# Expert layer with transposed halves in two buffers, thirty warming matmuls, and the second val evicted ahead of the first maximum

**Profile.** The page is one execution under the profiler, slowest core; times in us unless marked ns, Lnnn a source line. Parts: engine busy times, 40 slices in busy tenths (PEclk is TensorE's granted clock), DMA queues, the critical chain, the costliest instruction groups (busy, mean ns, idle before and its releaser), DMA issues.

```text
span 306.7 us, 5303 instructions
## 1 busy us (share of the span) xinstructions
PE 290.6 (95%) x1422; PEld 141.3 (46%) x1437; DVE 255.6 (83%) x422; ACT 225.2 (73%) x311; POOL 234.6 (76%) x258
## 2 busy tenths in 40 slices
PE   1889999999999999999999999999999999999994
PEld 1445555544544545444334444444444444444453
DVE  5679977879979885799989899998898889887972
ACT  6949687767968756777997797777866886776650
POOL 3454863789888868957678799999889887977862
PEclk9979999999999999999999999999999999999998
DMA  7796787988886997213153635865444433543142
GB/s 251 245 316 208 293 292 275 385 249 260 229 189 138 246 261 315 88 60 87 37 100 71 118 74 120 126 150 98 110 114 109 88 73 79 120 86 87 52 103 106
DMA packets 58886, 49.10 MB, mean 160 GB/s; under 512 B 51119, under 2 KB 51119, under 8 KB 56560
## 3 DMA queue, kind: packets, MB, share of 16 engines
q1 hardware_dynamic: 54304, 35.43, 45.0%
q0 software_dynamic: 4560, 13.40, 12.8%
HBM read 28.35 MB, written 10.00 MB: 125 GB/s over the span
## 4 chain that ended last, share of the span: by engine, by line
PE 79%; DVE 7%; DMA 6%; issue 3%; ACT 2%; POOL 1%; DVEq 0%; ACTq 0%; POOLq 0%
PE banks L627 24%; PE banks L717 17%; PE banks L708 17%; PE banks L729 17%; DMA tern<-h_sb 5%; PE banks L634 2%; PE banks L602 1%; DMA xg<-in_x,gather_at 1%; PE banks L748 1%; DVE bn L1119 1%; POOL w_both L484 1%; DVE h_sb L1134 1%; DVE gu_sb L1138 1%; ACT turned L873 1%; DMA tok<-in_itok_BxS 1%
## 5 line engine op out<-in xcount | busy, mean ns | idle before, releaser
L627 PE MATMUL banks<-w_both,turned 128*128 x348 | 81.5, 383 | 1.4 <-ACT turned L873 0.8
L484 POOL TENSOR_TENSOR w_both<-raw 128x1024 f32<-128x1024 f32 (+1 forms) x32 | 75.0, 2343 | 6.7 <-DVE raw L1236 5.6
L953 ACT ACTIVATE w_both<-w_both,magic,raw 128x1024 f32 (+1 forms) x31 | 38.3, 1234 | 30.9 <-DVE raw L1253 30.9
L717 PE MATMUL banks<-tern,raw 128*128 128x512 bf16 x255 | 60.3, 379 | 0.7 <-DVE raw L1228 0.7
L708 PE MATMUL banks<-tern,raw 128*128 128x512 bf16 x251 | 59.9, 379 | 0.7 <-DVE raw L1236 0.4
L729 PE MATMUL banks<-tern,xg 128*128 128x512 bf16 x232 | 55.6, 379 | 0.5
L627 PEld LDWEIGHTS banks<-w_both,turned 128*128 128x128 f16 x348 | 34.3, 99 | 39.4 <-issue 5.3
L1228 DVE SCALAR_TENSOR_TENSOR raw<-banks,raw 128x1024 f32<-128x1024 f32 x32 | 41.0, 1280 | 8.0 <-issue 7.2
L1236 DVE SCALAR_TENSOR_TENSOR raw<-banks,raw 128x1024 f32<-128x1024 f32 x32 | 40.9, 1277 | 3.7 <-PE banks L717 3.7
L1243 DVE TENSOR_REDUCE raw<-w_both 128x1 f32<-128x1024 f32 (+1 forms) x32 | 38.8, 1211 | 4.0 <-POOL w_both L484 3.6
L717 PEld LDWEIGHTS banks<-tern,raw 128*128 (+1 forms) x256 | 24.9, 98 | 31.3 <-DVE raw L1228 1.6
(11 more groups left out here) (139 smaller groups left out, 412.5 us busy)
## 6 DMA issues: line engine op xcount, KB each, us to landing
raw<-in_ctx SPq DMA_DIRECT2D x4, 1024.0 KB, 6.8
raw<-in_L_ffn_gate_w SPq DMA_DIRECT2D x4, 1024.0 KB, 6.0
raw<-in_L_ffn_val_w SPq DMA_DIRECT2D x4, 1024.0 KB, 6.5
raw<-in_L_ffn_out_w SPq DMA_DIRECT2D x4, 1024.0 KB, 5.9
raw<-x_low SPq DMA_DIRECT2D x8, 257.5 KB, 3.8
raw<-x_high SPq DMA_DIRECT2D x8, 257.5 KB, 3.3
raw<-in_L_ffn_gate_b SPq DMA_DIRECT2D x1, 1024.0 KB, 8.2
raw<-in_L_ffn_val_b SPq DMA_DIRECT2D x1, 1024.0 KB, 9.6
```

The source lines that it names most:

```text
L484: nc.gpsimd.tensor_tensor(z[:, t % 2, 2 * D * c:2 * D * c + width], g_sb[:, c, 0:width], v_sb[:, c, 0:width], ALU.mult).then_inc(z_made, 1)
L627: last = nc.tensor.matmul(acc[:, :], a[:, k * P:(k + 1) * P], flat(w[:, bass.ds(e4 + k, 1), :]), start=(k == 0 and i == 0), stop=(k == KD ...
L717: last = nc.tensor.matmul(ring[pair][:, b, :], flat(xiT[:, bass.ds(t % 2, 1), k, :]), tern[:, G + k * HC + 2 * c + b, :], start=(k == 0), ...
L953: nc.scalar.activation(zq[:, a:b], flat(z[:, bass.ds(t % 2, 1), a:b]), ACT.Identity, scale=flat(sc[:, bass.ds(t, 1), 12:13]), bias=magic[: ...
```

**Old kernel.**

- time, median of 3: 308.0 us (307.81 to 308.88)
- profiled execution: 308.44 us, span 306.7 us
- TensorE (PE) busy: 290.6 us, 95% of the span
- VectorE (DVE) busy: 255.6 us, 83%
- ScalarE (ACT) busy: 225.2 us, 73%
- GpSimd (POOL) busy: 234.6 us, 76%
- first product of the expert stage starts: 17.59 us
- first gate of the FFN starts: 131.5 us
- chain that ended last, by engine: PE 79%, DVE 7%, DMA 6%, issue 3%, ACT 2%, POOL 1%

**Computes.**

```python
x = x + tanh(g_xattn[0]) * experts(layernorm(x), token_ids, ctx)      # 4 experts, each 512 x 512
x = x + tanh(g_ffn[0]) * ffn(layernorm(x))
# x: (4, 512, 512) f32, 2048 tokens of 512

def experts(h, ids, W):                 # one expert per token, by its id
    e = min(clip(ids, 0, 24999) // 6250, 3)
    return (silu(h @ W[e].T) * (h @ W[e].T)) @ W[e].T

def bit_linear(x, w, b):
    gamma_x = max(abs(x), axis=-1)               # per token
    x_dq = round(x * 127 / gamma_x) * gamma_x / 127
    gamma_w = mean(abs(w))
    w_dq = clip(round(w / gamma_w), -1, 1) * gamma_w
    return x_dq @ w_dq.T + b

def ffn(x):                             # 512 -> 2048 -> 512
    return bit_linear(silu(bit_linear(x, gate_w, gate_b)) * bit_linear(x, val_w, val_b), out_w, out_b)
```

**Change tried.** The halves of h get a second buffer, in a free part of `tern`, with a semaphore for each; `h_hi(j)` waits for the transpose of unit j-2 in place of unit j-1. The late sums of slot 7 on ScalarE go ahead of `h_hi(9)`. `WARM` goes from 20 to 30. On VectorE `padding_before` goes from behind `unit_stats(0)` to ahead of `w_low(0)`. In every tile of the FFN `pre_val(t, 1)` goes ahead of `z_max(t, 0)`, and in tiles 2 to 13 ahead of `x_scales` too. GpSimd waits for its eight constants a little earlier.

```diff
-    WARM = 20
+    WARM = 30
...
-        h16 = h_sb[:, :].bitcast(f16)
+        h16 = tern[:, 2 * G + 14:2 * G + 16, :].rearrange("p g d -> p (g d)").bitcast(f16), h_sb[:, :].bitcast(f16)
...
+        def h16_of(j):
+            return h16[(j - H_DMA[0]) % 2]
...
-                sp.dma_start_transpose(hT_dma[:, j % 2, :, :].rearrange("p i (k m) -> p (i k) m", m=P), h16).then_inc(h_turned, 16)
+                sp.dma_start_transpose(hT_dma[:, j % 2, :, :].rearrange("p i (k m) -> p (i k) m", m=P), h16_of(j)).then_inc(*h_turn_of(j))
...
             def h_hi(j):
                 if j in H_DMA:
                     act.wait_ge(h_made, j + 1)
-                    if j == H_DMA[0]:
-                        act.wait_ge(hT_done, j)
-                    else:
-                        act.wait_ge(h_turned, 16 * (j - H_DMA[0]))
-                    nc.scalar.activation(h16[:, 0:D], hT_ps[:, :], ACT.Copy, scale=H_SCALE).then_inc(hThi_made, 1)
+                    if j == H_DMA[0] + 1:
+                        act.wait_ge(hT_done, H_DMA[0])
+                    elif j > H_DMA[0] + 1:
+                        act.wait_ge(*h_turned_to(j - 2))
+                    nc.scalar.activation(h16_of(j)[:, 0:D], hT_ps[:, :], ACT.Copy, scale=H_SCALE).then_inc(hThi_made, 1)
...
+                late_sums = sums[j > 1:]
+                if j + 2 == H_DMA[0]:
+                    for p in late_sums:
+                        sum_abs(p)
+                    late_sums = ()
                 if j + 2 in H_DMA:
                     h_hi(j + 2)
...
-                for p in sums[j > 1:]:
+                for p in late_sums:
                     sum_abs(p)
...
+            padding_before()
             w_low(0)
             w_low(1)
             unit_stats(0)
-            padding_before()
             norm(0)
...
                 pre_gate(t, 1)
                 if t == 3:
                     finish(0)
+                pre_val(t, 1)
                 if 2 <= t < TILES - 2:
                     x_scales(t + 2)
-                if 1 <= t < TILES - 1:
-                    z_max(t, 0)
-                pre_val(t, 1)
                 if t == 0:
                     x_max(3)
+                if t < TILES - 1:
                     z_max(t, 0)
+                if t == 0:
                     x_gamma(3)
                     x_scales(3)
```

More of the change, by code:

```diff
@@ L219, in gated_block @@
         wlo_pool, w_scaled, w_copied = sem("wlo_pool"), sem("w_scaled"), sem("w_copied")
-        h_turned, hTlo_half = sem("h_turned"), sem("hTlo_half")
+        h_turned, hTlo_half = [sem(f"h_turned{n}") for n in range(2)], sem("hTlo_half")
         h_half, hT_half, hThi_half = sem("h_half"), sem("hT_half"), sem("hThi_half")
@@ L242, in gated_block, with h_turn_of, h_turned_to @@
         o_last = sem("o_last")
+        def h_turn_of(j):
+            return h_turned[(j - H_DMA[0]) % 2], 16
+        def h_turned_to(j):
+            return h_turned[(j - H_DMA[0]) % 2], 16 * ((j - H_DMA[0]) // 2 + 1)
         block = ctx.enter_context(nc.Block(no_gpsimd_drain=True))
@@ L380, in _ @@
             pool.wait_ge(consts_made, 3)
+            pool.wait_ge(consts32, 8)
             nc.gpsimd.tensor_copy(ident16[:, :], ident32[:, :]).then_inc(consts16, 1)
@@ L485, in z_pair @@
                                         v_sb[:, c, 0:width], ALU.mult).then_inc(z_made, 1)
-            pool.wait_ge(consts32, 8)
             pool.wait_ge(gather_ready, 1)
@@ L656, in slot @@
                     if isinstance(j, int) and j in H_DMA:
-                        low_made = (h_turned, 16 * (j - H_DMA[0] + 1))
+                        low_made = h_turned_to(j)
                         pe.wait_ge(*low_made)
@@ L1105, in norm @@
                 elif j == H_DMA[-1] + 2:
-                    dve.wait_ge(h_turned, 16 * len(H_DMA))
+                    for j_last in H_DMA[-2:]:
+                        dve.wait_ge(*h_turned_to(j_last))
                 if j == 0:
@@ L1132, in h_low @@
                 dve.wait_ge(hThi_made, j + 1)
-                hi, lo = (h16[:, 0:D], h16[:, D:2 * D]) if j in H_DMA else hT_of(j)
+                hi, lo = (h16_of(j)[:, 0:D], h16_of(j)[:, D:2 * D]) if j in H_DMA else hT_of(j)
                 v.scalar_tensor_tensor(lo, hT_ps[:, :], H_SCALE, hi, ALU.mult, ALU.subtract).then_inc(hTlo_made, 1)
```

**Estimate beforehand.** TensorE is busy for 95% of the span, so time can only come from its waits or lower clock; start 1.3, padding 0.1, transposes 1.8 and FFN 0.2 sum to 3.4 us, so 304.6 us, range 303.3 to 306.4.

**After the run.** Change in run time: -0.42%.

| | before | changed |
|---|---|---|
| time, median of 20 executions each | 308.57 us (307.27 to 312.06) | 307.07 us (305.83 to 310.64) |
| ratio | | 0.9958, 95% interval 0.9942 to 0.9974 |
| profiled execution | 308.44 us, span 306.7 us | 306.82 us, span 305.1 us |
| first product of the expert stage | 17.59 us | 17.75 us |
| transposes of slot 7 begin (`turn_gu`) | 59.65 us | 58.17 us |

The kernel is faster by 0.4%, 1.3 us by the ratio, where 3.4 us were forecast; 307.07 us lies above the range of 303.3 to 306.4 us. The chance of 0.87 was given to faster by over 0.5%; 0.4% falls in the class that was given 0.09. Averages of single executions further down leave out three disturbed ones, one each of the changed kernel, of the buffers alone and of 40 warming matmuls; their mean granted clocks were 0.988, 0.991 and 0.988.

What follows compares the result with a forecast made beforehand.

Steps and rivals of the forecast that it cites:

- The warming: Kernel start: ten more warming matmuls end near 16.6 us, close most of the gap before the clock drop; 1.3 of 1.9 us.
- The padding work: Kernel start: earlier padding work gives at most 0.2 us, as longer warming occupies TensorE meanwhile; 0.1 us counted.
- The transposes: From 59.65 to 95.33 us: second buffer overlaps h's transposes with making the halves; 1.8 of 1.9 us counted.
- The FFN: FFN tile 2: the gate's 0.42 us wait for the second val can shrink, the next, 0.66 us, cannot; 0.2 us.
- the trade that was forecast: FFN tile 2: gate waits 0.42 us for second val; next wait, 0.66 us, depends on VectorE's unchanged work; 0.2 us.
- The danger named: FFN: second val's eviction waits, VectorE's slack runs out, 13 tiles grow some 0.4 us each: 309.8 us; chance of slower 0.04.

**Why the prediction was right in direction and wrong in size.**

The main cause of the measured gain is the second buffer for the halves of h. Alone, with the late sums moved for it, it brings the kernel to 0.9950 (0.9920 to 0.9981) of the time before; the whole change reaches 0.9958 (0.9942 to 0.9974). The longer warming, which the prediction counted as a gain of 1.3 us, saves nothing and by all signs costs: with 20, 30 and 40 warming matmuls and all else of the change kept, the ratios are 0.9928 (0.9902 to 0.9955), 0.9958 and 1.0008 (0.9980 to 1.0037). The new order in the FFN gives 0.4 us in the traces.

**The warming: the step that failed.** The prediction read in the one trace of before that the granted clock fell to 0.57 between 18 and 22 us and that eight product matmuls took 3.03 us, put the cost at 1.9 us and counted 1.3 us as returned by ten more warming matmuls. The drop lasted 3.4 us at half the clock, which can cost 1.7 us at most, and it is not in every execution. A drop of that size leaves a mean granted clock of 0.9945 over 306.7 us, and of 55 executions of the kernel before in the experiments 21 had a mean under 0.996. (The profiled one has 0.991, as the clock is at half once more behind 304.9 us, where TensorE is done. Of the other executions only the mean is on record, so that their drops lie at the start too is an assumption.) Those 21 took 309.57 us on average, the other 34 took 308.28 us. So an execution with a drop is 1.3 us longer, which is 0.5 us on the average of all, and that is about all that doing away with every drop could return. With the two buffers alone and 20 warming matmuls the profiled execution had no drop at all and its first product started at 17.67 us, as early as with 30 in the changed kernel (17.75 us).

The other side of the step is the end of the warming, whose price the prediction put at nothing. It placed this end at 16.6 us, from the pace in one trace, and even that lies behind 16.18 us, where TensorE began to turn h in the trace of before. The matmuls go from 0.43 to 0.22 us apiece at a moment that differs between executions, 11.4 us in the trace of before and 14.0 us in that of the kernel before with the start's part of the change alone (thirty warming matmuls, and the padding work and a wait of GpSimd moved ahead). So thirty of them end at 17.0 us in the trace of the changed kernel and at 17.8 us with the start alone, while the first half of h is there near 15.6 us. What ends behind h delays everything after it. Among the executions with a mean clock of 0.996 or more, which have no drop to gain from, the start alone took 309.19 us against 308.28 us: a loss of 0.9 us. The changed kernel took 307.00 us with 30 warming matmuls, 306.34 us with 20 and 308.94 us with 40. Of all executions on record, whatever else was changed, a mean under 0.996 had 27 of 79 with 20 warming matmuls, 10 of 53 with 30 and 1 of 12 with 40. So more warming may make the drop rarer; from 20 to 30 that would be worth 0.2 us on average, and these numbers don't settle it.

The Trainium skill, in "TensorE: Matmul & The Clock Gate", section "Part 1: The HAM clock gate", says of the matmuls at the lower clock at a kernel's start that the same kernel measures 6, 11 or 14 of them. The traces agree: by their pace of 0.43 us they were 7 in the execution of before and 13 in that of the start alone.

**The padding work: real, but hidden in this change.** The prediction gave 0.1 us to the earlier padding work on VectorE. With 20 warming matmuls the first product starts at 17.04 us with the padding and the wait of GpSimd moved, and at 17.67 us without them, 0.6 us later. The traces of the two split this in halves: VectorE had the first gathered rows at 13.28 against 13.61 us, which the padding does not explain, and from there to the making of h passed 1.89 against 2.19 us, which is the padding out of the way. With 30 warming matmuls TensorE is busy beyond that moment and nothing of it shows.

**The transposes: right mechanism, size near, in part by luck.** The prediction said that each unit's transpose ran in series with the making of the next unit's halves, up to 7.1 us for a slot of 5.63 us, and counted 1.8 us for letting them overlap, 1.4 us of its full 1.9 us between slots 7 and 13 and 0.5 us behind them. The second buffer alone measured 1.5 us by its ratio (0.0050 of 308.6 us), where the interval reaches from 0.6 to 2.5 us, and 1.7 us among the executions with a mean clock of 0.996 or more (306.59 against 308.28 us). In its trace the gain lies otherwise: 0.5 us from slot 7 to slot 13 (35.2 against 35.7 us, where 34.3 us would be without any wait) and 0.8 us from there to slot 18 (34.9 against 35.7 us). With the whole change and 20 warming matmuls the first stretch took 34.7 us; in the changed kernel as it stands 36.8 us, longer than before.

What is missing are waits for a transpose itself: 0.4 us for one of 7.07 us in the trace of the buffers alone, and 1.5 us for the first in that of the changed kernel. A first transpose of 6.3 us also stood in the trace of the start alone, with a single buffer, so the second buffer does not make it. The traces show what goes with it: whether the 1 MB load of out weights ahead of it is still under way. Where that load had landed, the first transpose took 3.1 to 3.2 us (three traces, load issued 5.0 to 6.3 us ahead of the transpose); where the two overlapped by 0.4 us, in the trace of before, it took 4.1 us; where the load was issued only 2.0 to 2.6 us ahead, it took 6.2 to 6.4 us and the load 6.9 to 7.8 us in place of 4.6 to 5.0 us (three traces, all with 30 warming matmuls). With the last three weight loads cut to an eighth, the wait for the first transpose went away, and another of 1.3 us came further on; the ratio was 0.9922 (0.9892 to 0.9952). The later long transposes, and why the load was issued anywhere from 58.6 to 64.0 us in the eight traces, stay open.

**The FFN: right, a little low.** The prediction gave 0.2 us to the earlier eviction of the second val. From the last transposes ahead of the first gate to the end passed 175.2 to 175.3 us in the four traces with the old order (the kernel before and the changed kernel with the order put back among them) and 174.8 to 174.9 us in the four with the new one. That is 0.4 us. Of it 0.26 us are the trade that was forecast: the wait of 0.42 us went down to a gap of 0.11 us and the next went up from 0.66 to 0.94 us, and from the gate ahead of both (147.87 us before, 146.66 us after) to the val behind them (157.85 and 156.38 us) pass 9.98 and 9.72 us. The rest lies further on, such as a gap of 0.22 or 0.23 us between 177 and 183 us in the three other traces with the old order, which is 0.06 us in the changed kernel's. By whole times the share is not resolved: with the old order the changed kernel took 0.9972 (0.9941 to 1.0003) of the time before, against 0.9958. The danger named, that VectorE's slack runs out and 13 tiles grow, did not come.

In sum, without a drop of the clock: about +0.9 us from the start, -1.7 us from the buffers, -0.3 to -0.4 us from the order, against -1.3 us measured for the whole (307.00 against 308.28 us).

**What to carry to other kernels.**

A feature of a single trace that hangs on the granted clock is worth its cost times the share of executions that show it; look at the mean clock of all executions before counting it. Work that only keeps an engine warm is free until the real input arrives and delays everything after, so its length is set against the latest end it can have, not the one in the trace. A serial chain through one buffer, set against the length of the slot that it must fit, was the better guide here: its 1.8 us lie within the 0.6 to 2.5 us measured, though the gain fell on other slots than it said. A transpose's own time is no constant in such a sum: the same one took 3.1 us with no load beside it and over 6 us beside a 1 MB load.

**What the runs showed of the hardware that was not expected.**

The moment at which the warming matmuls change pace, from 0.43 to 0.22 us, lay between 11.4 and 14.0 us in the eight traces, with the same work of TensorE ahead of it. The granted clock of the windows view reads 1.00 from 8 to 12 us in the traces of before and after, although the pace there is that of the lower level, 0.43 us as in the drop behind 18 us. In all eight traces the record of the clock begins only with the change of pace (11.4 us before, 12.2 us after), and the view shows 1.00 for the time that has no record. So at the start of a span the pace of equal matmuls tells the clock, and a reading of 1.00 there does not.

GpSimd issued the first gather at 9.88 us in the trace of before and 9.94 us with the buffers alone, but at 9.24 to 9.29 us in the traces of the changed kernel, the start alone and the changed kernel with 20 warming matmuls, though the indices were made at the same time. The difference between them in GpSimd's program at this place is a wait for eight constants, long made, that stands far ahead of the gather in place of right before it. It was not tried by itself. The first rows came only 0.3 us earlier by it: VectorE began on them at 13.2 to 13.3 us in place of 13.6 us.
